# Row maxima of the attention one slot earlier, and half of the constant rows cleared later

## What was changed

Slot s now scores slot s + 2. VectorE builds the row of slot s + 1 at the head of its work for slot s, and TensorE transposes the maxima of s + 1 after the first key tile of s. Before the first slot, TensorE scores the pieces of two slots. The steps over which pieces and values are spread are changed. VectorE clears and fills the constant rows of the even heads at the start, those of the odd heads after the maxima of the second slot; the waits on them are split.

```diff
@@ -1215,8 +1215,8 @@
             at = lambda x: n * min(max(x - first, 0), steps) // steps
             return range(at(k), at(k + 1))
 
-        PIECE_STEPS = [(0, 2), (0, 4), (3, 6)]
-        VALUE_STEPS = [(1, 3), (2, 7), (1, 9)]
+        PIECE_STEPS = [(0, 3), (3, 6), (1, 8)]
+        VALUE_STEPS = [(1, 3), (1, 7), (1, 9)]
 
         with nc.Block() as block:
             @block.sync
@@ -1253,7 +1253,6 @@
                 nc.gpsimd.affine_select(out=blocks[:, :, :], in_=blocks[:, :, :], compare_op=ALU.not_equal, fill=1.0,
                                         base=-CQ, pattern=[[-1, CQ], [0, P]], channel_multiplier=1).then_inc(masks_made, 1)
                 pool.wait_ge(masks_made, 3)
-                pool.wait_ge(others_cleared, 4)
 
                 for h in range(H):
                     j, b = h // 2, h % 2
@@ -1262,6 +1261,7 @@
                         pool.wait_ge(v_staged, h)
                     if h >= 2:
                         pool.wait_ge(keyed, NK * (h - 1))
+                    pool.wait_ge(others_cleared, 2 * (h % 2) + 2)
                     nc.gpsimd.tensor_copy(QM[b][rows, :], QT[rows, j, :]).then_inc(q_staged, 1)
                     pool.wait_ge(hi_staged, h + 1)
                     nc.gpsimd.tensor_tensor(K_lo[b][rows, :], KT[rows, j, :], K_hi[b][rows, :].bitcast(F32),
@@ -1341,28 +1341,31 @@
                                             psM[0:2 * CQ, 0:P].rearrange("p (o n) -> p o n", o=1).broadcast_to([2 * CQ, n, P]),
                                             blocks[:, 0:n, :], ALU.mult).then_inc(max_ready, 1)
 
-                for b in range(2):
+                def clear(b):
                     _, others = halves(b)
                     nc.vector.memset(QM[b][others, :].bitcast(F32), 0.0)
                     nc.vector.memset(K_lo[b][others, :].bitcast(F32), 0.0).then_inc(others_cleared, 1)
-                dve.wait_ge(others_cleared, 2)
-                for b in range(2):
-                    o = (1 - b) * DH
+                    dve.wait_ge(others_cleared, 2 * b + 1)
+                    o = others.start
                     nc.vector.memset(K_lo[b][o:o + 2 * CQ, :].bitcast(F32), 1.0).then_inc(others_cleared, 1)
+
+                clear(0)
+                stage(0)
                 dve.wait_ge(masks_made, 3)
-                stage(0)
-                maxima(0, 0)
-                max_row(0, 0)
+                maxima(*SLOTS[0])
+                max_row(*SLOTS[0])
+                maxima(*SLOTS[1])
+                clear(1)
                 for s, (h, c) in enumerate(SLOTS[:-1]):
+                    max_row(*SLOTS[s + 1])
                     if c == 1 and h + 1 < H:
                         stage(h + 1)
-                    maxima(*SLOTS[s + 1])
-                    max_row(*SLOTS[s + 1])
+                    if s + 2 < len(SLOTS):
+                        maxima(*SLOTS[s + 2])
 
             @block.tensor
             def _(pe):
                 pe.wait_ge(masks_made, 3)
-                pe.wait_ge(others_cleared, 4)
 
                 def score(h, s):
                     b = h % 2
@@ -1413,23 +1416,26 @@
                     if kt == KEYS[c] - 1:
                         last.then_inc(attended, 1)
 
-                for s in pieces(0):
-                    score(0, s)
-                turn_maxima(0, 0)
+                for slot in SLOTS[0:2]:
+                    for n in pieces(slot[1]):
+                        score(slot[0], n)
+                    if slot == SLOTS[0]:
+                        turn_maxima(*slot)
                 for s, (h, c) in enumerate(SLOTS):
                     if c == 0:
+                        pe.wait_ge(others_cleared, 2 * (h % 2) + 2)
                         pe.wait_ge(q_staged, h + 1)
                         pe.wait_ge(k_split, h + 1)
                     pe.wait_ge(max_ready, s + 1)
-                    after = SLOTS[s + 1] if s + 1 < len(SLOTS) else None
+                    after = SLOTS[s + 2] if s + 2 < len(SLOTS) else None
                     to_score = pieces(after[1]) if after else []
                     n_values = KEYS[SLOTS[s - 1][1]] if s else 0
                     for kt in range(KEYS[c]):
                         keys(h, c, kt)
+                        if kt == 0 and s + 1 < len(SLOTS):
+                            turn_maxima(*SLOTS[s + 1])
                         for n in spread(len(to_score), kt, *PIECE_STEPS[c]):
                             score(after[0], to_score[n])
-                        if after and kt == KEYS[c] - 1:
-                            turn_maxima(*after)
                         for n in spread(n_values, kt, *VALUE_STEPS[c]):
                             values(s - 1, n)
                 for n in range(KEYS[SLOTS[-1][1]]):
```

## What the kernel has to compute

```python
q = _l2norm(q) * scale * qn_g
k = _l2norm(k) * scale * kn_g
scores = jnp.einsum('bhqd,bhkd->bhqk', q, k) * dh ** (-0.5)
causal = jnp.tril(jnp.ones((n, n), bool))
scores = jnp.where(causal, scores, jnp.finfo(scores.dtype).min)
attn = jax.nn.softmax(scores, axis=-1)
o = jnp.einsum('bhqk,bhkd->bhqd', attn, v)
```

## The kernel as it stood

| | before |
|---|---|
| median of 3 runs | 1083.38 us |
| the profiled execution | 1081.32 us |
| its span | 1079.6 us |
| mean granted TensorE clock | 0.896 |
| TensorE matmul, busy | 862.9 us (80%) |
| VectorE, busy | 520.8 us (48%) |
| ScalarE, busy | 289.7 us (27%) |
| GpSimd, busy | 367.6 us (34%) |

### Profiler output for the unedited kernel

How to read it: one execution, slowest core, us unless ns; L and a number is a source line. 1 busy time by engine, 2 the same in 40 slices (tenths; PEclk the granted TensorE clock), 3 DMA queues, 4 the chain that set the end, 5 groups by cost and what they waited for, 6 DMA issues and landing times. The chain is left out here.

```text
span 1079.6 us, 11815 instructions
## 1 busy us (share of the span) xinstructions
PE 862.9 (80%) x3856; PEld 620.5 (57%) x3856; DVE 520.8 (48%) x904; ACT 289.7 (27%) x542; POOL 367.6 (34%) x290
## 2 busy tenths in 40 slices
PE   0791388788788328997488888889599999999998
PEld 0681144444344116776265555566488678888887
DVE  6543477767867244675644444444143332222222
ACT  1010000000000043432444555554333302223332
POOL 6002777777771024110412222220010303333332
PEclk9996698788788758999699999999979889999999
DMA  6314888878882240000100000000110201111002
GB/s 166 141 49 138 253 233 246 244 226 251 258 242 42 30 179 0 1 0 1 39 1 1 1 1 1 0 1 1 28 56 1 80 0 40 39 39 39 0 1 95
DMA packets 52185, 85.36 MB, mean 79 GB/s; under 512 B 23045, under 2 KB 28805, under 8 KB 52146
## 3 DMA queue, kind: packets, MB, share of 16 engines
q0 software_dynamic: 15120, 48.10, 15.9%
q1 hardware_dynamic: 33170, 32.75, 9.5%
q10 hardware_dynamic: 3856, 4.02, 1.1%
HBM read 72.91 MB, written 11.93 MB: 79 GB/s over the span
## 5 line engine op out<-in xcount | busy, mean ns | idle before, releaser
L838 PE MATMUL psum<-G,onehot 128*128 128x512 f32 x314 | 185.0, 732 | 52.5 <-DVE G L777 52.5
L710 POOL DMA_INDIRECT G<-source_table,source x157 | 168.1, 1071 | 63.1 <-issue 57.6
L1768 DVE SCALAR_TENSOR_TENSOR X<-psum,gates,X 128x512 f32<-128x512 f32 x80 | 60.0, 751 | 148.0 <-PE psum L1800 148.0
L1411 PE MATMUL psum<-PT,Vs 128*128 128x256 f32 (+3 forms) x352 | 119.5, 448 | 1.4 <-ACT sum_rows L1293 1.4
L838 PEld LDWEIGHTS psum<-G,onehot 128*128 128x128 f32 x314 | 55.4, 221 | 97.2 <-DVE G L777 72.5
L1396 PE MATMUL psum<-Qs,K_hi 128*128 128x256 f32 (+3 forms) x176 | 90.4, 516 | 24.9 <-ACT PT L1304 15.6
L1304 ACT ACTIVATE PT<-psum 128x256 f32<-128x256 f32 (+3 forms) x176 | 74.0, 434 | 123.2 <-PE psum L1399 122.7
L1327 DVE TENSOR_REDUCE neg_max<-psum 128x1 f32<-128x128 f32 (+4 forms) x80 | 67.2, 849 | 75.7 <-PE psum L1380 66.0
L840 PE MATMUL psum<-weight_parts,onehot 128*128 128x16 f32 (+1 forms) x157 | 102.7, 654 | 0.0
L1696 POOL TENSOR_TENSOR hid_lo<-hid,hid_hi 128x1024 fp32r<-128x1024 f32 (+1 forms) x24 | 48.3, 2029 | 146.1 <-ACT hid_hi L1729 146.1
L777 DVE TENSOR_TENSOR G<-G,weight 128x512 f32<-128x512 f32 (+1 forms) x157 | 97.5, 687 | 0.0
(11 more groups left out here) (240 smaller groups left out, 1627.7 us busy)
## 6 DMA issues: line engine op xcount, KB each, us to landing
targets_row<-in_dst_dram SPq DMA_DIRECT2D x12, 832.0 KB, 4.9
expert_raw<-in_L_ffn_W_dram SPq DMA_DIRECT2D x16, 512.0 KB, 4.7
sums<-flush POOLq DMA_DIRECT2D x13, 264.0 KB
sums<-zeros POOLq DMA_DIRECT2D x1, 2640.0 KB
source_table<-row SPq DMA_DIRECT2D x10, 260.0 KB, 2.0
G<-source_table,source POOLq DMA_INDIRECT x157, 3.9
sums_then_results<-sums ACTq DMA_DIRECT2D x1, 2112.0 KB, 14.4
out_dram<-X SPq DMA_DIRECT2D x4, 512.0 KB
```

The lines of the kernel that those rows point to most:

```text
L710: nc.gpsimd.indirect_dma_start(G[b][0:ne, t, :], None, source_table, bass.IndirectOffsetOnAxis(ap=source[b][0:ne, t:t + 1], axis=0)).then_ ...
L838: nc.tensor.matmul(psN[b][:, :], onehot[b][0:ne, t, :].bitcast(F32), G[b][0:ne, t, 0:D], start=(t == 0), stop=(t == nt - 1))
L1411: last = nc.tensor.matmul(psO[:, lo:hi], Vs[h % 2][:, kt, :], PT[s % 2][kt][:, lo:hi], start=(kt == 0), stop=(kt == KEYS[c] - 1))
L1768: nc.vector.scalar_tensor_tensor(X[:, t, :], psE[t % NO][:, :], gates[:, t, bass.ds(e, 1)], X[:, t, :], ALU.mult, ALU.add).then_inc(mixed, 1)
```

## A guess before measuring

The prediction took TensorE as nearly always busy in the attention, with ScalarE setting the end of recurring waits. Heads -0.5 us, start +1.6 us and end -1.4 us gave -0.3 us: 1083 us, 8 in 10 between 1078 and 1087.

## On the chip

Change in run time: +0.31%.

The changed kernel took 1084.78 us (median of 20 runs, 1078.05 to 1089.68), the kernel before 1081.46 us in 20 runs beside it. The ratio is 1.0031 with a 95% interval of 1.0016 to 1.0045: slower by about 3.3 us.

What follows compares the result with a forecast made beforehand.

Steps and rivals of the forecast that it cites:

- the prediction's sum: Whole attention stage: gains in the heads, a loss at its start and a gain at its end, together -0.3 us.
- The maxima: TensorE's waits in the attention for the finished row (9.2 us) and split maxima (6.8 us): at most 16 us, almost none gained.
- -0.1 us: Each head of the attention: the changes to waits and scoring work sum to about -0.1 us per head.
- the 0.75 us before the first slot: TensorE's wait before each head's first slot: the only one on the path, 0.75 us, of which about half stays.
- 0.4 us lost: Third slot of each head: scoring work moved to where TensorE has no idle time costs about 0.4 us more.
- -0.5 us: Gain over seven heads of the attention, from about -0.1 us per head.
- The start: Start of the attention: scoring 4.2 us sooner, but four more reductions and about 4 us of clearing make it +1.6 us.
- The end: End of the attention: one slot scores nothing, -1.4 us.
- the 0.53 us saved on the maxima just before it lengthens the 1.80 us: Second slot's entry: ScalarE sets the end of TensorE's 1.80 us idle, so 0.53 us saved before it only lengthens it.
- ran inside this idle stretch: Second slot's entry: the first scoring piece, 0.62 us, ran while TensorE waited for ScalarE; some of that work moves out.

## Review

### Why the prediction was wrong

It said 1083 us, with 8 chances in 10 of 1078 to 1087, as the kernel before (then 1083.38 us) less 0.3 us. The median, 1084.78 us, lies in the range, but the kernel before took 1081.46 us beside it: the kernel is slower, by 0.31% (0.16 to 0.45), and a loss was not forecast. That the time came out within 2 us of the number is in part luck, as the kernel before was 1.9 us faster in these runs than in the three that the prediction started from.

**The main cause** is TensorE's granted clock, which the prediction's sum leaves out. The change empties the place where TensorE waits for ScalarE, which copies the next head's queries and keys at the entry of each head's second slot: 2.66 us idle (2.51 in every other head) where it was 1.80 us (1.65), and no scoring piece in it. Behind this gap the granted clock fell to half for about 3.4 us in five of the six heads that came to it at full clock, where it fell in three of six before; each fall made a head about 1.6 us longer (31.2 against 29.6 us). Putting seven throwaway matmuls into that gap in these six heads and changing nothing else took the changed kernel from a ratio of 1.0031 to 0.9921, to 1075.45 us, with no fall left in these heads. Four of them in the kernel before gave 0.9921 too, 1076.02 us. The attention, 4.30 us longer after the change in the traces, was 0.53 us longer with the gaps filled in both. The times agree with this but do not prove it alone, as each ratio is known to about 0.3 points, as much as the loss. A second fall, at the start, belongs to the same cause and is described below.

**The maxima: 16 us of waits, of which almost nothing would be gained.** Right as a whole. The wait for the finished row of maxima went from 9.2 us to none, the wait for split maxima from 6.8 to 7.9 us, and the wait for ScalarE rose from 15.6 to 25.1 us. With the gaps filled in both kernels a head takes about 29.65 us after and 29.75 us before: -0.1 us, as predicted. One of its terms missed: about half of the 0.75 us before the first slot was to remain, and 0.79 us remained there, as a wait for the split maxima in place of the row. The terms as given, half of 0.75 us gained and 0.4 us lost, also come to nothing rather than to -0.1 us, and seven times -0.1 is -0.7 and not -0.5 us; so the agreement of the head is partly luck.

**The start: scoring 4.2 us sooner, but +1.6 us in all.** Right in its mechanism, undersized. The wait for the first split queries fell from 11.2 to 6.8 us; clearing the constant rows inside the first slot made TensorE wait 4.32 us; ScalarE's first copies for the next head came 2.16 us later. What was left out is again the clock: it fell to half during the wait of 4.32 us and was still 0.50 over the first 10 us of the next head, and the head that followed took 31.58 us in place of 29.76, another 1.8 us. With the clearing moved to GpSimd these two terms went (the copies came 19.52 us after the stage's start in place of 23.92, the head took 28.85 us), but half clock in later heads took 4.4 us back, and the whole kernel gained nothing that could be told with certainty (ratio 0.9985, 0.9951 to 1.0018). With the gaps filled as well, the attention took 250.45 us in the trace, 5.1 us less than in the kernel before with its gaps filled: without the late clearing on VectorE and at full clock, the schedule does shorten this stage. In the total little of it was seen (1075.27 us).

**The end: -1.4 us.** Right in sign, undersized: -2.4 us between the two kernels with filled gaps; -0.8 us in the two traces without fill, where the kernel after had a fall in it and the kernel before none.

**The step that failed** is "the 0.53 us saved on the maxima just before it lengthens the 1.80 us", together with the scoring piece that "ran inside this idle stretch": more idle time in a place that another engine sets was entered as free, apart from 0.4 us of moved work. The runs showed in its place two more falls of the clock, about 3.2 us, and at the start, by the same omission, 1.8 us. Without these the traces' 4.30 us would be about -0.7 us, near the -0.3 us of the sum, though partly by luck: the start was 0.6 us and the end 1.0 us off, to opposite sides. The durations behind the gap were read from one head of the kernel before with a granted clock of 1.00, although three later heads of the same trace, with the same gap, took 31.1 to 31.4 us and showed half clock.

**What the single traces do not settle.** Moving one scoring piece out of the gap of the kernel before (2.27 us idle) did not raise the number of heads with half clock, three of seven, and the time stayed the same within its interval (ratio 1.0009, 0.9982 to 1.0036). So the length of the gap alone does not decide it; which heads are hit varies with nearly the same gap. In the changed kernel the length did matter: with four throwaway matmuls, which left 1.59 to 1.74 us idle, no filled head had a fall, and the ratio was 0.9959 (0.9943 to 0.9976). The mean granted clock over whole executions supports the direction: 0.887 over 20 runs of the changed kernel, 0.893 over 28 runs of the one before, 0.897 with seven matmuls in the gap of the changed kernel. The count of falls, five against three, rests on one trace of each kernel. Why the kernel before is hit in three of six heads at 1.65 to 1.82 us and the changed one in none at 1.59 to 1.74 us stays open.

### What to carry to other kernels

Idle time of TensorE is not free just because another engine sets its end; here half clock followed it. Look at the granted clock and at the duration of equal matmuls behind each gap, and over all repetitions of the loop and not one. When a wait is removed in front of a wait that another engine ends, the two add up to one longer gap, so keep some work for it, preferably useful work that is ready by then. And compare the kernels at an equal clock before judging a schedule; a few throwaway matmuls in the gap make that comparison cheap. A gain and a loss of the same size can hide in one total: here clearing rows inside the first slot cost the attention about as much as the new schedule gained (256.08 against 250.45 us at equal clock).

### What had not been expected of the hardware

- Gaps of only 1.65 to 1.82 us were already followed by half clock in three of six heads of the kernel before, while one of 2.51 us in the changed kernel was not (29.61 us for that head).
- Doing more work made the kernel faster: 42 added matmuls in all, 1.1 points of ratio.
- With 24 added matmuls the kernel before gained 7 us, though its trace showed three falls of about 1.6 us, 4.9 us; its stage was 4.8 us shorter in the trace, and where the rest was gained is not known.
